# Opening of a long-convolution stage: filter layers ahead of the first norm, a finer interleaving of the filter's later steps

## The diff under test

On every engine the filter's layers 0 and 1 stand ahead of, or around, the first norm. The steps after the layers are cut finer (the four value products in two pairs, one `yield` for each of the four spectrum steps) and spread among batch 0's projections and convolutions. The norm of batch 1 stands earlier on VectorE. On ScalarE an activation with scale 0 into an unused element of a tile stands ahead of the first sine. On TensorE `project(0)` of batch 1 (the second batch) stands ahead of `forward(1)` of batch 0, in an opening body for the first step alone; the wait for the filter's last spectrum step stands behind `project(2)` there, and a wait for all of its steps but the last stands ahead of `forward(0)`.

```diff
--- before.py
+++ after.py
@@ -2064,7 +2064,7 @@
 
 
 
-    grid, ks, in_loaded, rest_loaded = shared
+    grid, ks, idle, in_loaded, rest_loaded = shared
     ph = Phase(nc, ctx, "lf", room)
     tcol = ph.sb("tcol", [P, KT, 2])
     dec = ph.sb("dec", [P, D])
@@ -2135,7 +2135,8 @@
                 mm = pe.matmul(pk[k % 2][:, x, :], samples[:, x, k * P:(k + 1) * P], wo[:, :],
                                start=True, stop=True)
             mm.then_inc(mm_done, 1)
-        yield
+            if k % 2:
+                yield
         pe.wait_ge(rest_loaded, REST_COUNT)
         pe.wait_ge(v, VALUES)
         for k in range(KT):
@@ -2162,6 +2163,8 @@
             for q in range(2):
                 last = act.activation(env[:, k, q, :], dec[:, :], ACT.Exp, scale=tcol[:, k, q:q + 1])
         last.then_inc(act_done, 1)
+
+        act.activation(idle, dec[:, 0:1], ACT.Sin, scale=0.0)
         yield
         for l in range(3):
             act.wait_ge(v, LAYER * (l + 1))
@@ -2211,6 +2214,8 @@
         for k in range(KT):
             dve.wait_ge(mm_done, 3 + k + 1)
             step(dve.tensor_tensor(kf[:, k, :, :], pk[k % 2][:, :, :], env[:, k, :, :], ALU.mult))
+            if k == 1:
+                yield
         step(dve.tensor_tensor(kf[0:1, 0, 0, :], kf[0:1, 0, 0, :], fb[:, :], ALU.add))
         step(dve.tensor_tensor(ke[:, 0, :, :, :], kf[:, 0:QT, :, :], kf[:, QT:KT, :, :], ALU.add))
         step(dve.tensor_tensor(ke[:, 1, :, :, :], kf[:, 0:QT, :, :], kf[:, QT:KT, :, :], ALU.subtract))
@@ -2289,7 +2294,8 @@
     out_mm, z_done = ph.sem("out_mm"), ph.sem("z")
     added = ph.sem("added")
     in_loaded, rest_loaded = ph.sem("in_loaded"), ph.sem("rest_loaded")
-    lf = long_filter(nc, ctx, Room(nc, spectra_at), transform_banks, consts, (grid, ks, in_loaded, rest_loaded), *filter_args)
+    lf = long_filter(nc, ctx, Room(nc, spectra_at), transform_banks, consts, (grid, ks, hf[0][:, 0, 0:1], in_loaded, rest_loaded),
+                     *filter_args)
 
 
     ORDER = [(DH, "x1", 0), (2 * DH, "v", 0), (DH + 1, "x1", 1), (2 * DH + 1, "v", 1), (0, "x0", 0), (1, "x0", 1)]
@@ -2473,32 +2479,36 @@
 
         filt = lf["scalar"](act)
         next(filt)
+
+        next(filt)
         front.apply(act, x, x, 0, 0)
+        next(filt)
         take(0)(0, 0)
-        next(filt)
         take(1)(0, 0)
         act.wait_ge(padded, 1)
         act.wait_ge(in_loaded, IN_COUNT)
         keep_up(0)(0, 0)
         first_tap(0)(0, 0)
+
         next(filt)
         keep_up(1)(0, 0)
         first_tap(1)(0, 0)
         keep_up(2)(0, 0)
         first_tap(2)(0, 0)
-        next(filt)
         keep_up(3)(0, 0)
         first_tap(3)(0, 0)
         keep_up(4)(0, 0)
         front.apply(act, x, x, 0, 1)
         first_tap(4)(0, 0)
+
+        next(filt)
         keep_up(5)(0, 0)
+        first_tap(5)(0, 0)
+        next(filt)
         keep_vt((0, 1))(0, 0)
+        next(filt)
         keep_vt((2, 3))(0, 0)
         next(filt)
-        first_tap(5)(0, 0)
-        for _ in range(KT - 1):
-            next(filt)
         take(0)(0, 1)
         take(1)(0, 1)
         steps = Steps(act, BATCH, AHEAD, BEHIND, body)
@@ -2618,23 +2628,28 @@
         dve.memset(up[0][:, 0:2], 0.0)
         dve.memset(up[1][:, 0:2], 0.0).then_inc(padded, 1)
         filt = lf["vector"](dve)
+        next(filt)
         front_stats(0, 0)
         next(filt)
         next(filt)
         dve.wait_ge(in_loaded, IN_COUNT)
         conv(0)(0, 0)
         conv(1)(0, 0)
+
         next(filt)
         fold_vx(0)(0, 0)
+        front_stats(0, 1)
         conv(2)(0, 0)
+        next(filt)
         conv(3)(0, 0)
         fold_vx(1)(0, 0)
+        conv(4)(0, 0)
+
         next(filt)
-        front_stats(0, 1)
-        conv(4)(0, 0)
-        for _ in range(KT):
-            next(filt)
+        next(filt)
         conv(5)(0, 0)
+        next(filt)
+        next(filt)
         dve.wait_ge(rest_loaded, REST_COUNT)
         dve.wait_ge(lf["twice"], KT)
         steps = Steps(dve, BATCH, AHEAD, BEHIND, body)
@@ -2740,13 +2755,7 @@
                                        stop=h == DH - 1)
                 mm.then_inc(out_mm, 1)
 
-        def body(do):
-            do(-1, project_out)
-            do(0, forward(1))
-            do(1, project(0))
-            do(1, project(1))
-            do(0, forward(2))
-            do(1, project(2))
+        def later(do):
             do(0, inverse(0))
             do(0, forward(3))
             do(1, project(3))
@@ -2761,32 +2770,60 @@
             do(1, forward(0))
             do(2, turn(1))
 
+        def body(do):
+            do(-1, project_out)
+            do(0, forward(1))
+            do(1, project(0))
+            do(1, project(1))
+            do(0, forward(2))
+            do(1, project(2))
+            later(do)
+
         filt = lf["tensor"](pe)
         next(filt)
+        next(filt)
         turn(0)(0, 0)
+        next(filt)
         turn(1)(0, 0)
-        next(filt)
         pe.wait_ge(in_loaded, IN_COUNT)
         project(0)(0, 0)
         project(1)(0, 0)
+
         next(filt)
         project(2)(0, 0)
+        next(filt)
         project(3)(0, 0)
+        project(4)(0, 0)
+
         next(filt)
-        project(4)(0, 0)
         project(5)(0, 0)
+        next(filt)
         turn_vx((0, 1))(0, 0)
+        next(filt)
         turn_vx((2, 3))(0, 0)
         next(filt)
         turn(0)(0, 1)
+
+        pe.wait_ge(lf["done"], lf["count"] - 1)
         forward(0)(0, 0)
         turn(1)(0, 1)
         pe.wait_ge(padded, 1)
         pe.wait_ge(rest_loaded, REST_COUNT)
 
-        pe.wait_ge(lf["done"], lf["count"])
-        steps = Steps(pe, BATCH, AHEAD, BEHIND, body)
+        def opening(do):
+            do(1, project(0))
+            do(0, forward(1))
+            do(1, project(1))
+            do(0, forward(2))
+            do(1, project(2))
+
+            pe.wait_ge(lf["done"], lf["count"])
+            later(do)
+
+        steps = Steps(pe, BATCH, AHEAD, BEHIND, opening)
         steps.skip(2)
+        steps.head(1)
+        steps.body = body
         steps.rest()
 
     return {"sync": sync, "gpsimd": gpsimd, "scalar": scalar, "vector": vector, "tensor": tensor,
```

## What the kernel has to compute

```python
def _L0_attn_ref(u, in_w, in_b, short_w, short_b, mlp_w1, ..., freq, filt_bias, out_w, out_b):
    up = jnp.einsum('bld,de->ble', u, in_w) + in_b
    up = up.transpose(0, 2, 1)
    uc = lax.conv_general_dilated(up, short_w[:, None, :], (1,), [(2, 2)], feature_group_count=INNER, ...)
    uc = uc[..., :L] + short_b[None, :, None]
    x0, x1, v = (uc[:, :D], uc[:, D:2 * D], uc[:, 2 * D:])
    z, t = _pos_emb(L)
    h = jnp.sin(freq * (z @ mlp_w1 + mlp_b1))
    h = jnp.sin(freq * (h @ mlp_w2 + mlp_b2))
    h = jnp.sin(freq * (h @ mlp_w3 + mlp_b3))
    h = h @ mlp_wo
    k = (h * _decay(t)).T
    vx = v * x1
    y = jnp.fft.irfft(jnp.fft.rfft(vx, n=n) * jnp.fft.rfft(k, n=n), n=n)[..., :L]
    v = y + vx * filt_bias[None, :, None]
    yv = (v * x0).transpose(0, 2, 1)
    return jnp.einsum('bld,de->ble', yv, out_w) + out_b
```

## The kernel as it stood

| what | before |
|---|---|
| median of 3 runs | 2923.74 us (2921.78 to 2933.01) |
| profiled execution: its own time, its span | 2925.44 us, 2923.5 us |
| TensorE busy over the span | 2753.1 us, 94% |
| VectorE, ScalarE, GpSimd busy | 1717.1, 1431.5, 677.1 us |
| mean granted TensorE clock | 0.974 of full speed |
| TensorE busy, clock, from 0 to 10 us | 3.67 us, 1.00 |
| from 10 to 20 us | 0.00 us, 1.00 |
| from 20 to 30 us | 5.43 us, 1.00 |
| from 30 to 50 us | 20.00 us, 1.00 |
| from 50 to 70 us | 7.60 us, 0.57 |
| from 70 to 90 us | 13.43 us, 0.76 |
| from 90 to 112 us | 19.08 us, 0.99 |
| from 112 to 124 us | 6.44 us, 0.72 |
| from 124 to 165 us | 40.37 us, 1.00 |

### Profiler output for the unedited kernel

One profiled execution on the slowest core, in us unless ns is written; L12 is line 12 of the kernel. 1 busy time (PEld: TensorE's weight loads), 2 busy tenths in 40 slices (PEclk: granted clock), 3 DMA queues, 4 the chain that ended last, 5 costly groups with the idle time before them and its releaser, 6 DMA issues.

```text
span 2923.5 us, 43096 instructions
## 1 busy us (share of the span) xinstructions
PE 2753.1 (94%) x16116; PEld 2121.5 (73%) x16116; DVE 1717.1 (59%) x3382; ACT 1431.5 (49%) x2352; POOL 677.1 (23%) x677
## 2 busy tenths in 40 slices
PE   5799999869979999989999999999999999999997
PEld 2365565547757878878878787878787877778897
DVE  6698899747746676654535354534444353556665
ACT  3444434236634444336655455554555455545553
POOL 0244345437731221110101010110101010211112
PEclk8999999989989999999999999999999999999999
DMA  2245665545640110120101032321333133577641
GB/s 89 45 86 114 119 136 104 102 101 133 157 108 31 43 43 29 36 107 10 44 15 44 15 115 102 134 103 58 130 138 137 44 123 130 183 242 267 199 111 58
DMA packets 176299, 291.36 MB, mean 100 GB/s; under 512 B 13107, under 2 KB 136965, under 8 KB 166928
## 3 DMA queue, kind: packets, MB, share of 16 engines
q1 hardware_dynamic: 150160, 238.95, 24.8%
q0 software_dynamic: 25984, 50.34, 9.7%
HBM read 188.59 MB, written 67.11 MB: 87 GB/s over the span
## 4 chain that ended last, share of the span: by engine, by line
PE 75%; DMA 7%; DVE 6%; POOL 4%; issue 3%; ACT 3%; SPq 1%; POOLq 0%; DVEq 0%; ACTq 0%
PE t_pg L98 8%; PE t_pg L100 8%; PE t_pg L99 8%; PE t_pH L98 4%; PE t_pH L100 4%; PE t_pH L99 4%; PE t_pH L1236 4%; PE t_pH L1238 4%; PE t_pH L1237 4%; DMA hy_pm<-hy_pm 4%; PE la_pA L98 2%; POOL hy_yf L2366 2%; PE la_pA L100 2%; PE t_pT L1944 2%; PE la_pA L99 2%
## 5 line engine op out<-in xcount | busy, mean ns | idle before, releaser
L1213 DVE TENSOR_TENSOR t_gp_lo<-t_gp_lo_whole,t_gp_hi 128x512 fp32r<-128x512 f32 x512 | 415.6, 814 | 713.1 <-ACT t_gp_hi L1208 711.0
L1203 ACT ACTIVATE t_gp_lo_whole<-t_pg,t_b 128x512 f32<-128x512 f32 x384 | 261.9, 682 | 411.2 <-PE t_pg L100 406.1
L98 PE MATMUL t_pg<-t_hp_hi,t_w_lo 128*128 128x512 f32 x1024 | 407.6, 398 | 0.0
L100 PE MATMUL t_pg<-t_hp_hi,t_w_hi 128*128 128x512 f32 x1024 | 404.1, 395 | 0.0
L99 PE MATMUL t_pg<-t_hp_lo,t_w_hi 128*128 128x512 f32 x1024 | 404.0, 395 | 0.0
L1208 ACT ACTIVATE t_gp_hi<-t_gp_lo_whole 128x512 fp32r<-128x512 f32 x512 | 323.7, 632 | 16.3
L1236 PE MATMUL t_pH<-t_w_hi,t_gp_lo 128*128 128x256 f32 x1024 | 289.9, 283 | 0.0
L1238 PE MATMUL t_pH<-t_w_hi,t_gp_hi 128*128 128x256 f32 x1024 | 287.0, 280 | 0.0
L1237 PE MATMUL t_pH<-t_w_lo,t_gp_hi 128*128 128x256 f32 x1024 | 286.7, 280 | 0.0
L98 PEld LDWEIGHTS t_pg<-t_hp_hi,t_w_lo 128*128 128x128 f32 x1024 | 193.5, 189 | 47.9 <-ACT t_gp_lo_whole L1203 10.1
L100 PEld LDWEIGHTS t_pg<-t_hp_hi,t_w_hi 128*128 128x128 f32 x1024 | 193.6, 189 | 44.8
(11 more groups left out here) (255 smaller groups left out, 5331.5 us busy)
## 6 DMA issues: line engine op xcount, KB each, us to landing
t_tw<-expert_rows_dram SPq DMA_DIRECT2D x64, 1024.0 KB, 7.2
hy_pm<-hy_pm POOLq DMA_DIRECT2D x64, 512.0 KB, 4.8
t_xres<-x_after SPq DMA_DIRECT2D x32, 512.0 KB, 5.5
t_base<-base_rows_dram SPq DMA_DIRECT2D x64, 256.0 KB, 7.8
batch_weights<-t_mw SPq DMA_DIRECT2D x64, 256.0 KB, 2.3
t_raw<-batch_weights SPq DMA_DIRECT2D x128, 128.0 KB, 6.6
hy_x<-u_dram SPq DMA_DIRECT2D x16, 512.0 KB, 5.7
hy_zy<-u_dram POOLq DMA_DIRECT2D x8, 1024.0 KB, 9.6
```

The costliest lines, as they stand in the source:

```text
L98: pe.matmul(out, w_lo, x_hi, start=start, stop=False)
L100: return pe.matmul(out, w_hi, x_hi, start=False, stop=stop)
L1203: act.activation(self.g[s], self.pg[s][:, :], ACT.Gelu_apprx_tanh, bias=bias).then_inc(self.g_done, 1)
L1213: dve.tensor_tensor(self.gp[s][1][:, :], self.g[s], self.gp[s][0][:, :].bitcast(F32), ALU.subtract).then_inc(self.lo_done, 1)
```

## A guess before measuring

The prediction took the opening to be bound by a ladder of short steps across engines that keep their order; 2923.7 us less about 19.5 (opening) and about 1.5 (projection moved forward) gave 2903 us, range 2894 to 2914.

## Measured

New time over old: 0.9911, so faster.

The changed kernel takes 2900.75 us (median of four runs, 2895.38 to 2903.97) against 2925.22 us (four runs, 2921.78 to 2933.01), 24.5 us less. The ratio is 0.9911, 95% interval 0.9885 to 0.9936. The before now has a fourth run, which moved its median up from the 2923.74 us of the prediction. The profiled execution took 2901.82 us, its span 2900.0 us.

What follows compares the result with a forecast made beforehand.

Steps and rivals of the forecast that it cites:

- a ladder of short steps: Opening: bound by short steps passing from engine to engine while each waits in its own order.
- every microsecond there arriving at the end: After the opening TensorE is nearly always busy, so a microsecond taken from the opening should reach the end whole.
- Layers in idle time: VectorE, opening: layer 0 runs at about 8.7 to 16.3 us in idle time; layer 1 starts near 21 instead of 32.23.
- Size of the opening's gain: Opening, walked with old step durations: first products start at 92 to 95 us instead of 112.80, 18 to 21 us less.
- The last convolution: First batch's, formerly between the filter's last spectrum step and the products: now lies inside the opening.
- The projection moved forward: TensorE: a batch-one projection fills the wait before forward(1); its own 3.5 us count as near zero.
- forward(1)'s higher clock: TensorE, forward(1), 5.50 us after 7.04 us of idling: with the wait filled, 1 to 2 us are gained.
- Sum: Whole kernel: 2923.7 less about 19.5 and about 1.5 is 2903 us.
- The way to the slower side: Opening: the first norm, 4.3 us later, delays all behind it and finer steps don't win it back, giving 2928 us.

Runs made afterwards that it cites:

- the five other orders: Partial variants: layers only 2920.56 us, spread only 2910.65, both without project(0) moved 2903.6 (one run), whole change with spectrum steps back 2909.42, with batch 1's norm back 2902.98.

## Afterwards

### Why the prediction was right, and what it mis-sized

**Main cause.** The change took 24.5 us off (ratio 0.9911), mainly because the filter's later steps no longer stand in the engines' queues behind batch work that they don't need: the first spectrum matmul started 15.4 us after the filter's values were folded, and now it starts 0.14 us after. That spreading alone, with the layers where they were, brought the first products with the filter's spectrum from 112.80 to 99.87 us and the kernel to 2910.65 us, 12.3 us below the kernel before as timed beside it. With the four spectrum steps and batch 0's last convolution put back behind the transposes of the folded input, the first products came 7.7 us later than with the whole change, and the kernel took 2909.42 us, only 14.9 us below the kernel before as timed beside it. With the norm of batch 1 alone put back they came 2.4 us later. The placing of the value products alone was not tried.

**What bounds the opening.** The prediction called it a ladder of short steps across engines that keep their order, and counted on every microsecond there arriving at the end. Both hold, the second within the scatter of what follows. Batch 0's output projection starts 24.7 us sooner. From that start to the end of the span it is 2749.8 us before, 2750.9 after, and 2746.6 to 2750.4 in the five other orders that were run.

**Layers in idle time.** For VectorE it put the filter's layer 0 at 8.7 to 16.3 us, the norm 4.3 us later, layer 1 near 21 and layer 2 near 32. The trace has 8.65 to 16.2, 4.2 later, 21.12 and 33.65. These times were right or near, but they are no measure of the gain: with the three layers and the early Sin load moved alone the first products came only 2.8 us sooner, at 2920.56 us, not distinguishable from before. VectorE waited 4.10 us for the first convolution, whose tokens' second transpose stood behind layer 2's matmul on TensorE, and picked the filter's values up 7.6 us after they were there. Together with the spread the same reordering, the early Sin load with it, was worth 9.5 us (first products 99.87 to 90.40). The prediction led with the layers and priced both parts in one number; the runs divide the 22.4 us at the first products into 2.8 for the layers alone, 12.9 for the spread alone, and 6.7 which only both together have.

**Size of the opening's gain: the term that was mis-sized.** It walked each engine's new order with old durations and reached folded values near 64 us, the last spectrum step done at 91 to 93 and the first products at 92 to 95, that is 18 to 21 us less. Measured: 65.5, 89.6 and 90.36, 22.4 us less. The values came 1.5 us later than walked, and the way from there took 24.9 us where 28 to 31 were forecast. From the folded values on, TensorE carries the chain for 10.6 us without a gap, at a granted clock of 1.00 from 70 to 90 us instead of 0.76. The eight matmuls of the first spectrum step on the chain took 4.19 us before and 3.67 after, so an old duration was 0.5 us too long there. The prediction doesn't give the single steps of its walk, so where the rest of the 3 to 6 us lay stays open. The last convolution, foretold to lie inside the opening, does: from the last spectrum step's end to the first products it is 0.8 us instead of 2.7. The wait added ahead of forward(0) costs TensorE 0.47 us of idle time.

**The projection moved forward.** Its work was counted as near zero, and forward(1)'s higher clock as 1 to 2 us. Both hold. Forward(1) took 3.60 instead of 5.50 us, and with the projection alone put back 5.37 us. All told the projection is worth 2.2 us at the start of the output projection, a little over the 1 to 2, and far from the 3.5 us of its own work.

**Sum.** 21 us were forecast and 24.5 measured; 2900.75 lies within 2894 to 2914. Of the difference 1.5 us are the median of the kernel before, 2925.22 over four runs where the forecast started from 2923.74 over three. The way to the slower side was that the later norm delays all behind it and isn't won back. The delay is there, but not by the norm: the first convolution starts at 44.59 instead of 39.81 us, and the chain of waits leads to it through the filter's layers. On TensorE the second transpose of the tokens waits behind layer 2's matmul, which waits 1.81 us for its sine and runs 3.64 us from 29.91; so the transpose starts at 33.48 instead of 26.11 us. No run tried layer 2 behind that transpose. The delay is won back by the folded values, which come 8.2 us sooner.

**A smaller part.** ScalarE's Sin table load stood on the chain before, and lies in an idle stretch now. Its timeline before:

```profile
24.88 1.08 ACT L2405 ACTIVATE hy_hf<-hy_pE 128x512 f32<-128x512 f32 x2 [2.06 <-PE hy_pE L2661]
25.98 1.28 ACT L2169 ACT_TABLE_LOAD   x1
27.28 1.06 ACT L2169 ACTIVATE lf_h<-lf_r 64x1024 f32<-64x1024 f32 x1
```

and after:

```profile
11.36 1.28 ACT L2167 ACT_TABLE_LOAD   x1
12.65 0.20 ACT L2167 ACTIVATE hy_hf<-lf_dec 128x1 f32<-128x1 f32 x1
```

It was not tried alone, so what it is worth is not shown. The Trainium skill, in "ScalarE: Activation LUTs", section "What ACT_TABLE_LOAD costs", gives about 1283 ns for the load and about 1380 ns for a drain. The trace has the 1.28 us of the load, but no drain beside it: before, the activations on either side stand within 0.1 us of the load, and the measurement decides.

**What stays open.** Batch 1's output projection starts 27.8 us sooner (211.38 instead of 239.16), 3.1 us more than batch 0's. From one to the other it is 65.4 us before, 62.3 after, and 63.7 in all five orders between. Of the 65.4 us, 1.7 are one group of sixteen matmuls of an inverse stage, from 226.30 us on, which took 5.41 us instead of 3.72, at a granted clock of 0.64 over its first 2.7 us. The last 1.4 us are two waits of TensorE for GpSimd's sums, 0.69 and 0.34 us after and 1.23 and 1.22 in each of the five orders. Why only the whole change shortens them is open, and also whether it lasts: by the span's end the start-to-end times named above differ by 1.1 us the other way. No number above rests on it.

### What to carry to other kernels

In an opening where several engines hand short steps to each other, look in the chain of waits for steps that stood behind work which they don't need; the distance from "input ready" to "started" (15.4 us here) prices the reorder, idle time of an engine doesn't. A step brought forward is worth only what the next step in another engine's queue picks up: 11 us at one layer became 2.8 us with the consumers left late, and 9.5 us with them moved. A step brought forward can also put itself ahead of something that the batch needs: read the chain up to each later start before you name what delays it. Where TensorE must wait for a product, independent work ahead of the next matmul cost nothing here and kept its clock up, which gave 1.8 of 2.2 us.

### What the runs showed of the hardware

Eight 128x512 matmuls took 3.60 us at a granted clock of 1.00, and 5.37 us behind a gap of 4.42 us of TensorE, with the clock at 0.61 in the first 2.4 us and 0.75 in the next 3.0. Before the change they took 5.50 us behind a gap of 7.04 us. The shorter gap itself stayed at full clock (1.00 from 90.6 to 95.1 us), and the lower level fell on the work behind it; in the longer gap the clock had already dropped (0.78 from 110.5 to 117.5 us).

In the first 50 us the granted clock is printed as 1.00 in both profiles, but the durations there aren't those of full speed: the first sixteen 128x512 matmuls of the projections took 9.03 us before and 9.16 after, where sixteen take 7.03 us later on. So that 1.00 doesn't tell whether TensorE had its full speed there.
